# Joint before a second attention: the last coupling layer's tanh input moved to the other stream's PSUM banks, score slots renumbered, one value projection behind the first scores, side work at other steps

### What is the reference?

```python
x = L0_attn_x                                  # (4, 1024, 128)
xn = _layernorm(x)
x = x + _L0_attn_ref(xn, ...) * _silu(_L0_ffn_ref(xn, ...))
xn = _layernorm(x)
s = _L1_attn_ref(xn, ...)                      # 16 heads of 8, causal, with alibi
g = _silu(_L1_ffn_ref(xn, ...))
x = x + s * g

# _L1_ffn_ref: three cycles
for _ in range(3):
    tf = _coupling_net(out, ...)               # gelu, gelu, gelu, sigmoid(h @ w4 + b4)
    coupling = 0.1 + adaptive_range * (0.7 * gf + 0.3 * tf - 0.5) * 2.0
    out = out + coupling * _twist(out)
```

### What was edited?

The last round's w4 layer writes `ps[0]` (`narrow`), and its tanh reads from there; w4 waits for the tanh of the round before in place of a wait behind it. The slots are taken in the order (2, 0, 1), so unit 0 goes to the first half of `ps[1]`, units 1 and 2 to the halves of `ps[0]`. The three waits of `freed` are the last g3, t0 and t1. The output bank is cleared before the last round's first twist, not after it. The first half of the last batch's values is projected between the two units of step 0, in one piece of four tiles; it was in two pieces at pairs 10 and 11. Other side pieces, the gate's tanh and its product move by one or two places.

```diff
+    def narrow(n):
+        return pa if n == ROUNDS - 1 else ps[n % 2]
...
-            nc.scalar.activation(t, ps[z][:, 2 * k:2 * k + 2, :], ACT.Tanh, bias=half_b[:, 0:1],
+            nc.scalar.activation(t, narrow(n)[:, 2 * k:2 * k + 2, :], ACT.Tanh, bias=half_b[:, 0:1],
                                  scale=0.5).then_inc(squashed[z], 1)
...
         twist(ROUNDS - 2, 1)
         room["dve_branch"](dve)
+        dve.wait_ge(*room["freed"][0])
+        nc.vector.memset(room["o_ps"], 0.0).then_inc(room["o_clear"], 1)
         twist(ROUNDS - 1, 0)
-        dve.wait_ge(*room["drained"])
-        nc.vector.memset(room["o_ps"], 0.0).then_inc(room["o_clear"], 1)
         twist(ROUNDS - 1, 1)
...
+            if n == ROUNDS - 1:
+                pe.wait_ge(squashed[1 - z], squash_count(n - 1, "t1"))
             for q in range(4):
                 rows = slice(H2 * q, H2 * q + H2)
-                ins = nc.tensor.matmul(ps[z][:, q, :], w4_all[rows, :], h3[rows, :], start=True, stop=True,
+                ins = nc.tensor.matmul(narrow(n)[:, q, :], w4_all[rows, :], h3[rows, :], start=True, stop=True,
                                        tile_position=(H2 * q, 0))
...
         last_layer(ROUNDS - 1)
-        pe.wait_ge(squashed[0], squash_count(ROUNDS - 2, "t1"))
...
-    room["freed"] = [(squashed[1], squash_count(ROUNDS - 1, f"t{k}")) for k in range(2)]
+    room["freed"] = [(squashed[1], squash_count(ROUNDS - 1, name)) for name in ("g3", "t0", "t1")]
...
+        if b == 0:
+            fill("v", B - 1, 0, 0)
         if 0 < b < B:
-            fill("mix", b - 1, 1, 4, 5)
+            fill("mix", b - 1, 1, 3, 4)
         if b < B:
-            fill("z", b, 0, 6, 7)
-            fill("z", b, 1, 8, 9)
+            fill("z", b, 0, 7, 8)
+            fill("z", b, 1, 9, 10)
         if b == 0:
-            fill("v", B - 1, 0, 10, 11)
-            fill("v", B - 1, 1, 12, 13)
+            fill("v", B - 1, 1, 13, 14)
...
-    TANH_AT = (17, 21)
-    GATE_AT = (10, 12)
+    TANH_AT = (19, 23)
+    GATE_AT = (10, 13)
...
-    scores, o_ps, side = room["scores"], room["o_ps"], room["side"]
+    o_ps, side = room["o_ps"], room["side"]
+    scores = [room["scores"][n] for n in (2, 0, 1)]
...
-                elif unit == SLOTS - 1:
-                    pe.wait_ge(*room["freed"][0])
+                elif 2 * (unit % 2) in places:
+                    pe.wait_ge(*room["freed"][unit])
...
             elif kind == "v":
-                pe.wait_ge(*room["freed"][1])
...
         for pair in range(LAST):
             even, odd = 2 * pair, 2 * pair + 1
-            if even < S:
+            if pair == 0:
+                score(0, (0, 1))
+                for one in pieces_at(pair):
+                    piece_of(*one)
+                score(0, (2, 3))
+            elif even < S:
                 score(even)
```

More of the change, by code:

```diff
@@ L2048, in pe_part, with score @@
     def pe_part(pe):
-        def score(t):
+        def score(t, places=range(G)):
             b, r = divmod(t, PER1)
@@ L2067, in score @@
             for n, (gs, kt, q0, at, w) in enumerate(pieces):
-                for place, i in enumerate(order):
+                for place in places:
+                    i = order[place]
                     part = slice(STACK * i, STACK * i + STACK)
@@ L2076, in score @@
                         ins.then_inc(scored, 1)
-            if ends_capped:
+            if ends_capped and G - 1 in places:
                 cap(len(pieces) - 1).then_inc(scored, 1)
@@ L2142, in pe_part @@
                 product(even - 1 - LAG1, 1)
-            for one in pieces_at(pair):
+            for one in pieces_at(pair) if pair > 0 else ():
                 piece_of(*one)
```

### What did one profiled run look like?

How to read it: one execution, slowest core, us unless ns; L and a number is a source line. 1 busy time by engine, 2 the same in 40 slices (tenths; PEclk the granted TensorE clock), 3 DMA queues, 4 the chain that set the end, 5 groups by cost and what they waited for, 6 DMA issues and landing times.

```text
span 881.6 us, 21910 instructions
## 1 busy us (share of the span) xinstructions
PE 786.7 (89%) x9238; PEld 302.3 (34%) x9238; DVE 421.4 (48%) x894; ACT 826.6 (94%) x921; POOL 215.9 (24%) x260
## 2 busy tenths in 40 slices
PE   3949999899999999999999999997988988978976
PEld 2412434234343334433343433222332323323322
DVE  7831174565557662677537588996031121121122
ACT  7759999999999999999999996769999999999996
POOL 2201120121212041102303021203234334334333
PEclk9969999999999999999999999997999999999999
DMA  6892020010200300303000007100202112023000
GB/s 188 279 294 47 2 78 2 18 61 3 78 26 25 125 2 3 101 25 97 29 3 24 26 35 208 43 31 1 60 19 89 35 56 89 13 78 90 13 2 25
DMA packets 31947, 53.43 MB, mean 61 GB/s; under 512 B 5480, under 2 KB 16360, under 8 KB 31848
## 3 DMA queue, kind: packets, MB, share of 16 engines
q1 hardware_dynamic: 31848, 52.01, 19.0%
HBM read 31.29 MB, written 20.71 MB: 59 GB/s over the span
## 4 chain that ended last, share of the span: by engine, by line
PE 69%; ACT 18%; DVE 4%; issue 3%; DVEq 0%; ACTq 0%
PE c_ps L1231 26%; PE c_ps L1216 13%; ACT c_ring L1920 12%; PE c_ps L112 10%; PE c_ps L2073 8%; PE c_ps L2112 8%; ACT c_ring L1011 4%; PE c_ps L1638 1%; DVE early L1583 1%; PE c_ps L1653 1%; ACT xs L1927 1%; PE c_ps L1645 1%; ACT c_ring L1441 1%; DVE y L1586 1%; ACT c_th L1462 0%
## 5 line engine op out<-in xcount | busy, mean ns | idle before, releaser
L1011 ACT ACTIVATE c_ring<-c_ps 128x1024 f32<-128x1024 f32 x512 | 473.3, 1032 | 10.6 <-PE c_ps L1216 10.2
L1231 PE MATMUL c_ps<-c_ring,vt 128*18 128x256 f32 (+1 forms) x3072 | 271.6, 456 | 0.0
L1920 ACT ACTIVATE c_ring<-c_ps 128x1024 f32<-128x1024 f32 x288 | 268.0, 1069 | 2.7 <-PE c_ps L2073 2.3
L2112 PE MATMUL c_ps<-c_ring,vt 128*18 128x384 f32 (+3 forms) x1672 | 153.2, 468 | 2.3 <-issue 0.9
L1216 PE MATMUL c_ps<-q_st,k_st 32*128 32x512 f32 x1024 | 130.7, 499 | 26.8 <-ACT c_ring L1011 20.8
L1945 POOL TENSOR_SCALAR_AFFINE_SELECT c_ring<-c_ring 128x512 f32<-128x512 f32 x128 | 84.4, 678 | 182.6 <-ACT c_ring L1920 182.5
L1231 PEld LDWEIGHTS c_ps<-c_ring,vt 128*18 128x18 f32 x3072 | 64.9, 97 | 143.1 <-issue 103.8
L2073 PE MATMUL c_ps<-q_st,k_st 32*128 32x512 f32 (+3 forms) x768 | 80.0, 418 | 35.2 <-ACT c_ring L1920 32.3
L1216 PEld LDWEIGHTS c_ps<-q_st,k_st 32*128 32x128 f32 x1024 | 50.3, 183 | 142.4 <-ACT c_ring L1011 133.5
L1032 POOL TENSOR_TENSOR early<-early 128x512 f32<-128x512 f32 x32 | 38.4, 1199 | 176.7 <-DVE early L1155 176.7
L2073 PEld LDWEIGHTS c_ps<-q_st,k_st 32*128 32x128 f32 x768 | 39.8, 186 | 106.5 <-ACT c_ring L1920 94.2
(11 more groups left out here) (241 smaller groups left out, 770.8 us busy)
## 6 DMA issues: line engine op xcount, KB each, us to landing
q_st<-q_hl SPq DMA_DIRECT2D x48, 256.0 KB
k_st<-k_hl SPq DMA_DIRECT2D x48, 256.0 KB
q_hl<-parts SPq DMA_DIRECT2D x12, 512.0 KB, 4.3
k_hl<-parts SPq DMA_DIRECT2D x12, 512.0 KB, 4.1
q_hl<-early SPq DMA_DIRECT2D x4, 512.0 KB, 4.9
k_hl<-early SPq DMA_DIRECT2D x4, 512.0 KB, 5.3
out_dram<-x SPq DMA_DIRECT2D x7, 256.0 KB, 4.0
x<-in_L_attn_x_dram SPq DMA_DIRECT2D x3, 512.0 KB, 6.2
```

Source lines behind the costliest of these rows:

```text
L1011: nc.scalar.activation(probs[t % RING][:, 2 * pair:2 * pair + 2, :], scores[unit % SLOTS][:, :, :], ACT.Exp).then_inc(expd, 1)
L1231: ins = nc.tensor.matmul(o_ps[32 * h:32 * h + 2 * W9, c0:c1], vt[b % 2][:, kt, gp, h, W9 * gs:W9 * gs + 2 * W9], probs[t % RING][:, h, c0: ...
L1920: nc.scalar.activation(probs[t % RING][:, first:first + 2, :], scores[unit % SLOTS][:, :, :], ACT.Exp).then_inc(expd, 1)
L2112: ins = nc.tensor.matmul(o_ps[32 * h:32 * h + 2 * W9, q0:q0 + w], vt[b % 2][:, kt, gp, h, W9 * gs:W9 * gs + 2 * W9], probs[t % RING][:, h, ...
```

### How long did it take before?

| | |
|---|---|
| median of the timed runs | 883.83 us (882.9 to 884.46, 3 runs) |
| profiled execution, its own time | 883.34 us |
| its span | 881.6 us |
| ScalarE (ACT) busy | 826.6 us, 94% of the span |
| TensorE (PE) busy | 786.7 us, 89% |
| VectorE (DVE) busy | 421.4 us, 48% |
| exponentials of the second attention, busy | 268.0 us, 288 instructions |
| idle of ScalarE just before them | 2.7 us |
| mean granted TensorE clock | 0.981 |

### What did the forecast say?

ScalarE was taken to set the pace. Behind the joint 1.04 us of waits and 0.6 us of slower exponentials made about 1.6 us, of which half, 0.8 us, was expected: 883.0 us, range 881.3 to 884.8 us.

### Did it help?

Run time stayed within half a per cent, down by 0.18%.

The changed kernel took 882.64 us in the median of 21 runs (881.96 to 884.52), the kernel before 884.12 us beside it (882.9 to 886.27, 21 runs). The ratio is 0.9982 with a 95% interval of 0.9977 to 0.9988: faster by 0.18%, and 1.5 us between the medians. The profiled execution took a span of 880.6 us against 881.6 us. The runs of one kernel spread over up to 3.4 us, most of the longer ones at a lower mean granted clock, so that medians of ten or twelve runs don't tell differences under about 0.1%.

A forecast was written before the change was run, and what follows sets the result against it.

The forecast's parts named there:

- no change over 0.2%: Whole kernel: a time within 0.2% of before, chance 0.65; faster by more 0.25, slower by more 0.10.
- 0.8 us were expected behind the joint: Start of the second attention, after the last tanh: about half of 1.6 us to be won, 0.8 us.
- no move of banks: First exponential: hardly earlier, as the tanh pair precedes it on ScalarE; slot order, earlier clearing and freed waits off the path.
- taking the value piece out of pairs 10 and 11: Pairs 10 and 11: removing the piece of about 1.1 us saves little beside a busy ScalarE.
- half of a possible 1.6 us: Ahead of step 1: value piece fills part of 2.64 us idle; 1.6 us if the clock stays up, 0.8 us expected.
- The price put on that low clock: Up to about 610 us: clock 0.50 costs 1.04 us of waits and 0.6 us of slower exponentials, about 1.6 us.
- the other side pieces can give or take some tenths of the remaining 1.3 us of waits: Rest of the second attention: the side pieces' new places gain or lose some tenths of 1.3 us.
- The way to a slower time: Behind the joint: low clock begins later, covers two more steps at 0.85 us each, 885.5 us; slower by over 0.2%, chance 0.10.
- TensorE busy all the time up to about 610 us: After the idle 2.64 us ahead of step 1: TensorE always busy at clock 0.50, ScalarE waiting 0.70 and 0.34 us.

### Why was the prediction right in the time and wrong in the place?

The forecast was 883.0 us with a range of 881.3 to 884.8 us and no change over 0.2% as the likeliest; 882.64 us and a ratio of 0.9982 (0.9977 to 0.9988) lie within it, though the interval reaches past 0.2%. But the gain didn't come from where the forecast had it, and that the time came out is in part luck: 0.8 us were expected behind the joint and did not come, and side work that was given a few tenths of either sign brought more than 1 us.

The main cause of the measured outcome is the new place of the side pieces in batches 1 to 3. (Side pieces are the projections and transposes that TensorE does between the steps of the second attention.) With the side pieces moved and the joint left as it was, the kernel took 882.99 us (ratio 0.9989, 0.9981 to 0.9998), and from its first to its last exponential 271.17 us, as with the whole change, against 272.27 us before. With the joint's part alone (the tanh input in the other banks, the slots renumbered, one value piece behind the first scores, all other side work where it stood) it took 884.13 us, ratio 1.0002 (0.9993 to 1.0011). The mechanism: step 10 took 2.15 us and step 11 2.09 us before, and 1.92 and 1.87 us after, 0.45 us in each of three batches. Pair 5 is steps 10 and 11, pair 6 steps 12 and 13. At these steps, whose scores come with small matmuls for the mask, TensorE was busy throughout, so what stood ahead of the next scores made ScalarE wait: at pair 5 a projection of 0.62 us, and ahead of step 12 a quarter of a product, 0.22 us, drawn forward by the transposes at pair 6. From the product's start to the next scores TensorE took 1.20 us at both places before, and 0.98 and 0.99 us after. With the projection alone moved, step 10 fell to 1.91 us and step 11 stayed at 2.09 us. That is the experiment for step 10; for step 11 no run moved the transposes alone, and the cause is read from the traces.

Point by point:

- That no move of banks can bring the first exponential forward much: right. It started at 599.82 us after and at 599.76 us before, behind the same tanh pair. The earlier clearing of the output bank (598.87 us, 602.89 us before) moved no product either (605.78 us, 605.71 us before).
- That taking the value piece out of pairs 10 and 11 saves little: right. Steps 20 to 23 of batch 0 took the same times before and with the joint's part alone (1.82, 2.35, 1.84, 1.83 us, then 1.84, 2.34, 1.83, 1.83 us).
- That the value piece, by filling part of TensorE's idle time ahead of step 1, keeps the clock up for half of a possible 1.6 us: this step failed. The piece of 1.08 us cut the idle time ahead of step 1 from 2.64 to 1.25 us, but the granted clock still fell to 0.50 (1.2 GHz) and covered the first products, so that ScalarE waited 0.70 and 0.63 us after, for 0.70 and 0.34 us before. From the first exponential to step 5 this stretch was 0.3 us longer in the profile with the whole change and 0.3 us shorter in that with the joint's part alone. It was 0.2 to 0.3 us longer in two kernels with the old joint as well (with the side pieces moved, and with one projection moved), so single profiles don't tell the joint's part here. In the time (ratio 1.0002, 0.9993 to 1.0011) nothing of the term shows, where -0.8 us was forecast; a gain of up to 0.6 us is not excluded. The forecast took half of a gain that came only when every gap was filled.
- The price put on that low clock was of the right kind and too small. With TensorE's remaining gaps filled by 10 more tiles of projection the clock stayed at 1.00 (2.4 GHz), and the stretch from the first exponential to step 5 took 9.1 us, for 11.0 us in the kernel before and 11.3 us in the changed one: 1.9 to 2.2 us where 1.6 was reckoned. The kernel took 881.06 us, 1.6 us less than the changed kernel (882.64 us), with the kernel before at 884.1 us beside both. In the single profile it is only 0.8 us ahead at the last exponential's end (871.27 us for 872.09), as its first exponential came 1.2 us later (601.07 us).
- That the other side pieces can give or take some tenths of the remaining 1.3 us of waits: this step failed in size. They gave 3 x 0.47 = 1.41 us in batches 1 to 3, more than the six waits there, which sum to 1.08 us. A wait also costs the overlap of two instructions: behind a wait two exponentials take 1.94 us, 0.97 us each, while in a long row twelve take 11.11 us, 0.93 us each. So a step with a wait of 0.15 to 0.22 us was 0.22 to 0.25 us longer. The Trainium skill, "ScalarE: Activation LUTs", section "What ACT_TABLE_LOAD costs", says that ScalarE instructions back to back overlap by about 93 ns; these traces agree: one by itself takes 1.02 us, two take 1.94 us and twelve 11.11 us, so each further one adds 0.92 us, 0.10 us less.
- The way to a slower time, a low clock that begins later and covers more steps at 0.85 us each, did not come. The low stretch did begin later (0.59 in 600 to 605 us, for 0.50 before) and the wait at about 610 us was 0.3 us longer, but two kernels with the old joint had the same (0.64 in that stretch, waits of 0.64 and 0.63 us): it differs between executions, and no run shows that the change does it.

The clock is the part where the reading was too hopeful. The prediction had TensorE busy all the time up to about 610 us; that is so from 605 us on, but from 600 to 605 us it was busy only 3.1 of 5 us in the kernel before. In the changed kernel it was busy 3.9 of 5 us up to 600 us, and then again 3.1 of 5 us, in short scores that each wait for an exponential. One piece ahead of these gaps doesn't fill the gaps. The Trainium skill, "TensorE: Matmul & The Clock Gate", section "What's actually happening", says that the array runs at 1.2 GHz when it has been idle and at 2.4 GHz when it has been busy; the runs agree: 0.50 with the gaps open, 1.00 with them filled.

Open: batch 0 loses 0.28 us at step 18 in each kernel that has the transposes at pair 9 (2.11 us for 1.83), and in none that hasn't; batches 1 to 3 don't lose it there. The same kernels have the gate's tanh at step 19 and not at step 17, so either may be behind it, or neither. ScalarE shows no wait at that step, and the cause isn't settled. The 1.1 us that two single traces differ by stand beside 1.5 us of the medians; the rest is of the size by which the first exponential's time differed between executions (599.8 to 601.1 us), and no run here tells it apart.

### What carries over to other kernels?

Side work in a pipeline costs by its place and not by its length: put it where the filling engine waits for the limiting one, and look for steps at which that engine's busy time has no gap (here the steps with extra matmuls for the mask). Waits of 0.2 us that come back in each batch add up beside the long waits of one joint, and here they were worth a third more than their idle time (1.41 us for 1.08). To keep TensorE's clock through a stretch of short dependent work, try to fill each of its gaps, with repeated work if there is nothing useful; here that held it at 1.00, and one piece at the start of the stretch did not. And before a difference of 0.3 us at one place of a single profile is put down to a change, look at the same place in a kernel that leaves this place alone.

### What did the hardware show that was not expected?

Useless work made the kernel faster: 10 more tiles of projection, about 2.8 us of TensorE's time, took 1.6 us off the changed kernel's median (881.06 us for 882.64), since they kept the granted clock at 1.00 where it was 0.50 up to about 611 us. And the clock's fall did not follow the program alone: the stretch from 600 to 605 us had a clock of 0.50 in the kernel before, and 0.64 in two other kernels with the same joint; with the new joint it was 0.59 in one kernel and 0.84 in the other.
